# Drains between GpSimd's pieces, Wk's high parts on ScalarE, and a new order at the start of an eight-core attention kernel

**Profiler page.** The page is one execution under the profiler, slowest core; times in us unless marked ns, Lnnn a source line. Parts: engine busy times, 40 slices in busy tenths (PEclk is TensorE's granted clock), DMA queues, the critical chain, the costliest instruction groups (busy, mean ns, idle before and its releaser), DMA issues.

```text
span 1146.6 us, 22049 instructions; the slowest of 8 cores (1138.6 to 1146.6 us)
## 1 busy us (share of the span) xinstructions
PE 1078.6 (94%) x8499; PEld 698.8 (61%) x8572; DVE 662.0 (58%) x1082; ACT 322.4 (28%) x568; POOL 191.1 (17%) x334
## 2 busy tenths in 40 slices
PE   4778989999999999999899999999999999999997
PEld 3335555668668667757757847847858744444443
DVE  6866656635555555465464474474431467666667
ACT  4721313122432442442441441441441420000000
POOL 0698888810000000000000000000000000000000
PEclk9988989999999999999999999999999999999999
DMA  8614333312212312212222122041036323444442
GB/s 265 169 58 127 111 128 112 129 38 74 57 37 75 57 38 75 38 56 75 33 52 69 25 75 65 23 81 47 2 74 195 101 65 101 129 131 127 144 131 92
DMA packets 89334, 99.79 MB, mean 87 GB/s; under 512 B 66192, under 2 KB 66192, under 8 KB 89232
## 3 DMA queue, kind: packets, MB, share of 16 engines
q1 hardware_dynamic: 67824, 78.46, 24.5%
q0 software_dynamic: 4224, 14.68, 4.0%
q10 hardware_dynamic: 17184, 5.25, 2.4%
HBM read 53.81 MB, written 29.36 MB: 73 GB/s over the span
## 4 chain that ended last, share of the span: by engine, by line
PE 84%; DVE 6%; DMA 3%; issue 2%; DVEq 2%; ACT 2%; POOL 1%; ACTq 0%; SPq 0%; POOLq 0%
PE PS L372 18%; PE PS L419 17%; PE PS L435 15%; PE PS L554 14%; PE PS L345 6%; PE PS L575 4%; DMA UTH<-BC 2%; PE PS L403 2%; PE PS L484 1%; PE PS L503 1%; PE PS L524 1%; PE PS L535 1%; PE PS L448 1%; DVE BC L858 1%; PE PS L511 1%
## 5 line engine op out<-in xcount | busy, mean ns | idle before, releaser
L372 PE MATMUL PS<-WV,UTH 128*128 128x512 bf16 x682 | 162.3, 387 | 16.7 <-DMA UTH<-BC 10.4
L554 PE MATMUL PS<-WV,WQ 128*128 128x512 bf16 x752 | 167.1, 379 | 1.1 <-issue 0.3
L554 PEld LDWEIGHTS PS<-WV,WQ 128*128 128x128 bf16 x768 | 74.9, 98 | 90.7 <-issue 0.7
L435 PE MATMUL PS<-UTH,WG 128*128 128x256 bf16 x1024 | 129.2, 273 | 0.0
L372 PEld LDWEIGHTS PS<-WV,UTH 128*128 128x128 bf16 x704 | 67.0, 99 | 99.6 <-issue 28.6
L1406 POOL TENSOR_SCALAR HBD<-HS,PAR 128x256 f32<-128x256 f32 x32 | 17.9, 572 | 652.8 <-PE PS L511 534.4
L435 PEld LDWEIGHTS PS<-UTH,WG 128*128 128x128 bf16 x1024 | 97.5, 98 | 18.7 <-issue 5.9
L419 PE MATMUL PS<-UTH,WK 128*128 128x256 bf16 x704 | 88.5, 274 | 0.0
L372 PE MATMUL PS<-WV,UTL 128*128 128x512 bf16 x339 | 84.7, 387 | 0.7
L345 PE MATMUL PS<-WF,UQT 128*128 128x512 bf16 x305 | 72.0, 388 | 9.8 <-ACT VS L1106 5.2
L419 PEld LDWEIGHTS PS<-UTH,WK 128*128 128x128 bf16 x704 | 69.4, 99 | 12.3 <-issue 0.6
(11 more groups left out here) (199 smaller groups left out, 1624.7 us busy)
## 6 DMA issues: line engine op xcount, KB each, us to landing
XS<-x SPq DMA_DIRECT2D x20, 512.0 KB, 4.3
x2s<-XS SPq DMA_DIRECT2D x16, 512.0 KB, 3.3
os<-OFS SPq DMA_DIRECT2D x16, 512.0 KB, 2.9
WQ<-os SPq DMA_DIRECT2D x16, 512.0 KB, 6.0
WK<-x2s SPq DMA_DIRECT2D x16, 512.0 KB, 4.8
y<-WK SPq DMA_DIRECT2D x15, 512.0 KB, 2.6
WG<-wf SPq DMA_DIRECT2D x8, 512.0 KB, 14.6
WQ<-wv SPq DMA_DIRECT2D x4, 512.0 KB, 18.6
```

What stands on the lines that cost most here:

```text
L372: ins = e.matmul(ps, x[:, dt * 256 + il * 128:dt * 256 + (il + 1) * 128], WV[:, c:c + 512], start=(n == 0), stop=(n == 23))
L435: ins = e.matmul(ps[:, m * 256:(m + 1) * 256], WG[:, c:c + 128], x[:, dt * 256:(dt + 1) * 256], start=(n == 0), stop=(n == 23))
L554: ins = e.matmul(ps, OT[t % 4][:, b:b + 128], WV[:, c:c + 512], start=(n == 0), stop=(n == 23))
```

**Starting point.**

| what | value |
|---|---|
| lowest of three runs | 1143.89 us |
| median of three runs (highest 1283.97 us) | 1228.94 us |
| the profiled execution's own time | 1148.13 us |
| its span | 1146.6 us, cores 1138.6 to 1146.6 us |
| TensorE busy | 1078.6 us (94%) |
| VectorE, ScalarE, GpSimd busy | 662.0, 322.4, 191.1 us |

**Computes.**

```python
x = x + 0.5 * ffn(layernorm(x), rhs)   # int8-rounded rows and columns, x @ rhs, scaled back
x = x + gla(layernorm(x))              # gated linear attention, 16 heads
x = x + 0.5 * ffn(layernorm(x), rhs)

# gla: q = x@Wq, k = x@Wk, v = x@Wv, g = x@Wg, gk = log_sigmoid(x@Wgk1@Wgk2 + b)/16
#   h = h*exp(gk) + k v^T ; o = q.h ; o = rmsnorm(o) * silu(g) ; out = o @ Wo
```

**Patch.** GpSimd drains between the 256-column pieces of Wv's and Wk's low parts (`apart`); its other pieces stay as they were. ScalarE casts Wk's high parts, six chunks before the roots of tile (0,1) and two after that tile's high part. The two value products of tile (0,0) are interleaved, with the one on Wv's low parts last and the transposes of tile (0,1) ahead of it (`pe_v_first`). VectorE makes the low part of tile (0,0) between the two steps of `dve_apply(0, 1)`. ScalarE makes the roots (`act_istd`) of round 1 before a value copy, and in rounds 1 and 2 the copy of the last value product comes before the roots `act_istd2(r + 1, 0)`.

```diff
@@ tensor
-                if (r, il, h) == (0, 0, 0) and n < 16:
-                    e.wait_ge(*at("g_wvl" if lo else "a_wvh", dt))
+    def pe_v_first(e):
+        ps = [unit(e, "v", 0, 0, h) for h in range(2)]
+        e.wait_ge(*at("a_uh", 0, 0))
+        for k, (x, lo) in enumerate(((UTH, 0), (UTL, 0), (UTH, 1))):
+            if k == 1:
+                e.wait_ge(*at("v_ul", 0, 0))
+            for h in range(2):
+                for dt in range(8):
+                    if h == 0 and k != 1:
+                        e.wait_ge(*at("g_wvl" if lo else "a_wvh", dt))
+                    c = lo * 8 * D + dt * D + h * 512
+                    ins = e.matmul(ps[h], x[:, dt * 256:dt * 256 + 128], WV[:, c:c + 512],
+                                   start=(k + dt == 0), stop=(k == 2 and dt == 7))
+                if k == 2:
+                    done(ins, "t_v", 0, 0, h)
+            if k == 1:
+                pe_u(e, 0, 1)
@@ tensor_body
-            pe_v(e, r, 0, 0)
             if r == 0:
-                pe_u(e, 0, 1)
-                pe_v(e, r, 0, 1)
+                pe_v_first(e)
@@ vector_body
-        dve_apply(e, 0, 1)
+        dve_f1(e, 0, 1)
         dve_ul(e, 0, 0)
+        dve_x2(e, 0, 1)
         dve_u(e, 0, 1)
@@ scalar_body
+    def act_wkh(e, c):
+        e.wait_ge(d_wk[c // 4], 16 * 4)
+        done(e.copy(WK[:, c * KD:(c + 1) * KD], WKS[c]), "a_wkh", c)
...
         act_uh(e, 0, 0)
+        for c in range(6):
+            act_wkh(e, c)
         act_istd2(e, 0, 1)
         for r in range(NP):
-            act_v(e, r, 0, 0)
             if r == 0:
                 act_uh(e, 0, 1)
+                for c in range(6, 8):
+                    act_wkh(e, c)
+                act_v(e, r, 0, 0)
                 act_v(e, r, 0, 1)
                 act_z(e, r)
+                act_istd(e, r + 1)
                 act_v(e, r, 1, 0)
-                act_istd(e, r + 1)
...
             act_decay(e, r)
-            act_istd2(e, r + 1, 0)
             if r > 0:
                 act_v(e, r, 1, 1)
+            act_istd2(e, r + 1, 0)
@@ gpsimd
+    def apart(e, n):
+        for i in range(0, n, 256):
+            if i > 0:
+                e.drain()
+            yield slice(i, i + 256)
...
+            if c > 0:
+                e.drain()
-            for p in pieces(D):
+            for p in apart(e, D):
                 ins = e.tensor_tensor(lo[:, p], WVS[c][:, p], hi[:, p], ALU.subtract)
             done(ins, "g_wvl", c)
         for c in range(8):
-            e.wait_ge(d_wk[c // 4], 16 * 4)
-            for p in pieces(KD):
-                ins = e.tensor_copy(WK[:, c * KD:(c + 1) * KD][:, p], WKS[c][:, p])
-            done(ins, "g_wkh", c)
-        for c in range(8):
-            e.wait_ge(*at("g_wkh", c))
+            e.wait_ge(*at("a_wkh", c))
+            if c > 0:
+                e.drain()
-            for p in pieces(KD):
+            for p in apart(e, KD):
                 ins = e.tensor_tensor(lo[:, p], WKS[c][:, p], hi[:, p], ALU.subtract)
             done(ins, "g_wk", c)
```

More of the change, by code:

```diff
@@ L178, in build_program @@
     A_ROUND = (0, 1, 2, 4, 6)
-    for nm in ("a_wvh", "g_wvl", "g_wkh", "g_wk", "v_wfm"):
+    for nm in ("a_wvh", "g_wvl", "a_wkh", "g_wk", "v_wfm"):
         signal(nm, chunks8)
@@ L596, in tensor_body @@
             else:
+                pe_v(e, r, 0, 0)
                 pe_z(e, r)
```

**Predicted.** TensorE was taken to bound the kernel nearly everywhere. Terms of 4 + 6 + 3 + 1.5 + 1.7, about 16 us, were taken as 15 us off some 1145 us: 1130 us, range 1121 to 1141.

**Outcome.** Run time went down by 1.2%.

The changed kernel took 1130.30 us, twice, against 1143.89 and 1144.72 us for the kernel before: a ratio of 0.9878, with a 95% interval from 0.9835 to 0.992, so about 14 us faster. All times in this text are of executions in which every core had a granted clock of 0.98 or more; two further executions of the changed kernel took 1317 us with four cores at 0.82 to 0.83, which puts the median of all four at 1223.89 us, and two of the kernel before took 1229 and 1284 us.

What follows compares the result with a forecast made beforehand.

Steps and rivals of the forecast that it cites:

- First term: Value products of tile (0,0): with both high-part products first, TensorE has work while GpSimd subtracts Wv's low parts; 4 us gained.
- Second term: VectorE's first mean subtraction, ahead of round 1's rounded rows: drains let it into GpSimd's run on Wk; 6 us gained.
- Third term: Rounds 1 and 2: ScalarE's earlier value copy frees a bank; 3 and 1.5 us gained, plus 1.7 us from faster products.
- The way to the other side: First products: costly drains and ScalarE's six casts make them wait longer and eat all savings, with the time at 1148 us.

**Why the prediction was right in time, and where its reasons were wrong.**

**The time.** Forecast were 1130 us, and 1121 to 1141 us; the kernel took 1130.3 us, against 1143.9 us before. The sum came out, but not by its terms: the third was mis-sized, the second put nothing on ScalarE's casts, which did its work without the drains, and a gain that was not foreseen filled the gap.

**The main cause of the outcome** is that TensorE lost its waits in round 0: of the 16.0 us that the cores gained between the first value product and the state products of the third round, 9.9 us lie ahead of the transposes of round 1's rounded rows. Two things share them. With both high-part products ahead of the low-part one, TensorE has work while GpSimd subtracts: with only the old order put back, the stretch up to the first gate product took 21.1 instead of 12.8 us, and the kernel 1136 instead of 1128 us. And VectorE's first mean subtraction is no longer held by GpSimd's work on Wk: with neither drains nor ScalarE's casts it was held for 9.3 to 11.1 us on five of eight cores and the kernel took 1138.8 instead of 1128.5 us. (The runs of this section, but for that with the late value copy, and the 1128 us they are set against have plain copies for the transposing DMAs of the later stages, worth 1 to 1.5 us.)

**First term, 4 us for the order of the value products.** Right: the stretch from the first value product to the first gate product fell from 17.6 to 12.8 us, 4.9 us by the cores' medians, although the drains made GpSimd's last part of Wv 3.8 us later against the first value product, and not some 2 us as forecast. The part of the term that stands for slow products behind the wait is not certain, though: with ScalarE's casts alone in the kernel before, the eight products behind the same wait of 2.6 us took 1.89 us on six cores and 3.62 us on two.

**Second term, 6 us because "a drain gives it that pause".** The forecast saw VectorE's subtraction of 6.32 us end with GpSimd's unbroken run on Wk, and took the cast that ScalarE takes over to be "off the path by then". The size was right (15.1 to 10.1 us up to the transposes of round 1, and 1.1 us behind them). The step that failed is that of the casts, put at nothing. In the kernel before, the casts alone took the stretch from the first value product to the state products of the third round from 164.7 to 154.8 us, and the kernel to 1134.0 to 1137.3 us: GpSimd was then done with Wk 5.5 us sooner. Drains alone took the stretch to 160.5 us and the kernel to 1138.7 us. In the changed kernel without drains, giving the casts back to GpSimd cost 11 us (1138.8 against 1128.0 us), while taking the drains out had cost nothing: 1128.0 us without them, 1128.5 us with them, and the subtraction took 1.2 us. Whether drains would do there without the casts was not run.

The premise, that an unbroken GpSimd run keeps VectorE out until it ends, is true in some moments and not in others: without drains it held on 19 cores (all eight of the kernel before, five with the new orders alone, six with the casts alone), failed on 19 others, and on two the subtraction came in the run's last piece. With drains between the pieces it held on none of the 40 cores of five kernels (at most 1.25 us). So drains do what the forecast says of them, but in the changed kernel VectorE got in without them on all eight cores.

The page "SBUF — State Buffer" of the Trainium skill, section "Who interferes with whom", says that a VectorE instruction in a mode that uses both its ports, which a `tensor_scalar` like this subtraction can enter, and a GpSimd instruction contend: whichever issues first has the shared ports for the whole instruction, and the other blocks fully. The trace agrees that they block each other (0.75 us for the subtraction alone, 0.99 us and more where it came second; eight of GpSimd's pieces took 5.56 instead of 5.06 us where VectorE got in), but here the hold outlasted the one instruction by far: 11.05 us, against some 0.63 us for one of GpSimd's pieces.

**Third term, 6.2 us for the early value copy (3, 1.5 and 1.7 us).** Mis-sized: putting the late copy back cost 0.8 to 1.4 us of time, and in round 1 not more than two executions of the same instructions differ (48.8 us with the late copy, 47.8 and 48.9 us with the early one). The step that failed is "the copy can only start after the decay, so 3 us and 1.5 us go": it freed the bank, but the next product on Wk needs the bank of the other half, which VectorE copies out only behind its scan, normalization and statistics. TensorE's wait of 3.60 us for ScalarE became one of 0.8 to 3.1 us for VectorE on the next product. It was VectorE's scan that set that wait from the start: on all eight cores of the kernel before the wait was 1.0 to 1.1 us shorter than the scan (3.60 us at 4.59 us, 2.11 us at 3.18 us).

**What made the sum come out.** Round 1 nevertheless gained 4.8 us, of which 3.7 us were there with the late copy too, and 1.6 us without the drains. In the kernel before, VectorE's scan in that round took 4.3 to 4.7 us on seven cores of eight; in the changed kernel it took 2.9 to 4.7 us, and the round 46.9 to 49.0 us on the seven cores where it took 4.3 us or less, 51.3 us where it took 4.7 us. The trace shows why the scan is long: GpSimd is still splitting weights, and one of the scan's four pieces, 0.72 us at the shortest, was held over a whole run of four casts, on seven cores of the kernel before and on three of the changed kernel. One such piece and the casts, on the kernel before:

```profile
145.48 1.98 DVE L858 TENSOR_TENSOR_SCAN BC<-BC,AMC,EP 128x256 f32<-128x256 f32 x1
...
145.49 1.42 POOL L1385 CAST WG<-GS 128x256 bf16<-128x256 f32 x4
```

It is the hold of the second term again, in a place where the change adds no drain: the changed kernel only shifted the round against GpSimd's work, and without drains five cores had such a piece. That this gain of 4.8 us stood where the third term had 6.2 us was luck.

**The way to the other side** that the forecast named, ScalarE's casts and the drains making the first products wait longer, came only where the order of the products was not changed with them: with drains and the old order TensorE waited 4.6 to 6.8 us for Wv's low parts.

**What to carry to other kernels.**

If a VectorE operation on SBUF takes many times its usual duration and ends with a run of GpSimd work, look at several cores: whether it gets in can hang on the moment, and a small move elsewhere can cure or bring it. Drains between GpSimd's pieces let it in on every core here, but they slow GpSimd, so give the engine that waits for GpSimd's result other work first. When a change has several members, put a price on each of them, also on one that looks to be off the path: it may move what is on it. And before counting a wait as gained, look at what the next instruction waits for: if both end with the same chain, the wait only moves.

**What the runs showed of the hardware that was not expected.**

The same subtraction, with GpSimd's run ahead of it and no drains, either got in within 0.6 us or was held to the end of the run, up to 17 pieces later; nothing in between was seen, and the held ones ended 0.55 us after the run on every core. By the trace's start times, requests 283 ns after the start of a GpSimd cast were held on two cores, and those 293 to 304 ns after it got in on three, in one and the same kernel. Behind the start of a subtracting piece, requests at 49 to 70 ns and at 508 to 517 ns got in on all sixteen cores of two kernels; those at 243 to 311 ns, eight cores of two other kernels, were all held, but so were those at 6 to 48 ns and at 446 to 582 ns. So the moment within the piece may matter, and is not all that does. Once VectorE had got in before or early in a run, its later subtraction in that run got in as well. What decides was not found.

A drain between GpSimd's pieces is not free: with drains the next piece on Wk started 0.14 to 0.16 us after the end of one, and without them pieces started every 0.63 us, at 0.67 us each. From first to last, the sixteen pieces on Wk took 15.1 us with drains and 11.1 us without, with VectorE getting in between them in both.
